# The q, k and v projections of a transformer block in Strassen's scheme, on eight cores

## The diff under test

The token tiles and the channels are split into 2 x 2 blocks, and so are 256 columns of weights (two blocks of 128 outputs times two halves of the channels). For each such block of weights, a unit makes seven products, each of 16 matmuls, in place of eight: four operands on the token side are sums of blocks (`s1` to `s4`), and four on the weight side (`t1w` to `t4w`), all made by VectorE in bf16; the results are put together in PSUM, in two float32 buffers and in the evictions. Tokens are taken in two halves of 1024: eight units of 512 columns of tokens and four of 256 for the first half, then four of 256 and ten of 512 for the second. The 4096 x 256 weights of a unit are loaded for each half, but for two loads that serve both. Two of the twelve blocks of the first half (512 of k's columns) stay plain products of 256 tokens, in the start. TensorE transposes the first eight tiles; the other eight are transposed by DMA into the places of the first half's operands, as those come free. v is now made transposed, stored to DRAM, and transposed back by DMA. The first half of k goes through DRAM. `wo` is cast in DRAM before it is loaded, and 18 of 32 casts of feed-forward weights move from the projections to the attention stage.

```diff
...
+LOADS = [("k", 0), ("k", 1), ("k", 2), ("k", 3), ("v", 0), ("v", 1), ("v", 2), ("v", 3),
+         ("q", 0), ("q", 1), ("q", 2), ("q", 3),
+         ("q", 1), ("q", 0), ("v", 3), ("v", 2), ("v", 1), ("v", 0),
+         ("k", 3), ("k", 2), ("k", 1), ("k", 0)]
+NL = len(LOADS)
...
+UNITS = [(j, (0, 1)) for j in range(2, 10)]
+UNITS += [(10, (0,)), (11, (0,)), (10, (1,)), (11, (1,)),
+          (11, (2,)), (10, (2,)), (11, (3,)), (10, (3,))]
+UNITS += [(j, (2, 3)) for j in range(12, NL)]
+NU = len(UNITS)
+KD = NU - 4
...
+P1, P6, P2, P5, P7, P3, P4 = range(7)
+PLAIN = [(0, 0), (0, 1), (4, 0), (4, 1), (1, 0), (1, 1), (0, 2), (4, 2), (1, 2),
+         (5, 0), (5, 1), (5, 2), (0, 3), (4, 3), (1, 3), (5, 3)]
...
+                def load_wa(j):
+                    g.dma_start(out=wr[set_of(j)][:, 0:2], in_=w_src(j, 0)
+                                ).then_inc(s_wa[set_of(j)].h, 16)
+                def load_wb(j):
+                    g.dma_start(out=wr[set_of(j)][:, 2:4], in_=w_src(j, 2)
+                                ).then_inc(s_wb[set_of(j)].h, 16)
+                def load_w(j):
+                    pj = max(i for i in range(j) if i != 1 and set_of(i) == set_of(j))
+                    pu = LAST_UNIT[pj]
+                    if pj == 0:
+                        g.wait_ge(s_pr.h, NPL)
+                        load_wa(j)
+                        load_wb(j)
+                        return
+                    g.wait_ge(s_T3.h, sums_of(pj) + 4)
+                    g.wait_ge(s_pr.h, made(pu, P2))
+                    load_wa(j)
+                    g.wait_ge(s_pr.h, made(pu, P3))
+                    load_wb(j)
...
+                nud = 0
+                for j in range(4, 12):
+                    load_w(j)
+                    if j in (5, 6, 7):
+                        t = j + 3
+                        g.wait_ge(s_tp.h, 4 * (t - 2))
+                        load_x(t)
+                    cast_ud(nud)
+                    nud += 1
...
+                for t in range(11, 16):
+                    g.wait_ge(s_tr[t - 11].h, 32)
                     load_x(t)
...
+                load_w(12)
+                load_w(13)
+                for j in range(14, NL):
+                    load_w(j)
+                    g.dma_start(out=wo_hh[j - 14], in_=wo_h[j - 14]).then_inc(s_wc.h, 16)
...
+                def t1_left(t, u, p):
+                    half, col = t % 4 // 2, t // 4 % 2 * 256 + t % 2 * 128
+                    sy.wait_ge(s_nv.h, t - 7)
+                    sy.wait_ge(s_pr.h, made(u, p))
+                    sy.dma_start_transpose(raw[half][0][:, :, col:col + 128],
+                                           xb[XSLOT[t]][:, 0:2048]).then_inc(s_tr[t - 8].h, 16)
...
+                for u in range(KD):
+                    if u == 9:
+                        t1_left(8, 9, P1)
+                        t1_left(9, 9, P1)
+                        t1_right(8, 9, P2)
+                        t1_right(9, 9, P2)
+                    store_c11(u)
+                    if u == 9:
+                        t1_left(10, 9, P5)
+                    if u == 11:
+                        t1_left(11, 9, P5)
+                        t1_right(11, 9, P4)
+                    store_c22(u)
+                    if u == 12:
+                        t1_left(13, 11, P1)
+                        t1_right(13, 11, P2)
+                    if u == 13:
+                        t1_left(14, 11, P5)
+                        t1_right(14, 11, P4)
+                    store_c12(u)
+                    if u == 9:
+                        t1_right(10, 9, P4)
+                    if u == 11:
+                        t1_left(12, 11, P1)
+                        t1_right(12, 11, P2)
+                    store_c21(u)
+                    if u == 13:
+                        t1_left(15, 11, P5)
+                        t1_right(15, 11, P4)
+                for i in range(8):
...
+                sy.wait_ge(s_pr.h, made(NU - 1, P6))
+                for f in range(8):
+                    sy.dma_start_transpose(v_sb[:, :, f * 128:(f + 1) * 128], vT_hh[f]
+                                           ).then_inc(s_vl.h, 16)
+                sy.wait_ge(s_wc.h, 16 * 8)
+                for cq in range(8):
+                    sy.wait_ge(s_pr.h, made(NU - 1, (P2, P5, P7, P3)[cq // 2]))
+                    sy.dma_start(out=wo_sb[:, cq, :, :],
+                                 in_=wo_hh[cq].rearrange("p (d m) -> p d m", d=8)).then_inc(s_wo.h, 16)
...
+                def product(u, bank, w, a, fresh):
+                    lo, n = cols(u)
+                    for ct in range(16):
+                        i = tn.matmul(ps_c[bank][:, 0:n], w[:, ct, :], a[:, ct, lo:lo + n],
+                                      start=(fresh and ct == 0), stop=(ct == 15),
+                                      skip_group_check=not fresh)
+                    i.then_inc(s_pr.h, 1)
...
+                for u in range(NU):
+                    j, gs = UNITS[u]
+                    first = u in (0, 12, 14)
+                    ss = {0: 0, 12: 6, 14: 14}.get(u, 0)
+                    tl = {12: 8, 14: 12}.get(u)
+                    tn.wait_ge(s_wa[set_of(j)].h, 16 * nth_in_set(j))
+                    if u == 0:
+                        tn.wait_ge(s_pl.h, NPL - 3)
+                    else:
+                        tn.wait_ge(s_c11.h, u)
+                    if tl:
+                        tn.wait_ge(s_tr[tl - 8].h, 32)
+                        tn.wait_ge(s_tr[tl - 7].h, 32)
+                    product(u, 0, b11(j), a11, True)
+                    tn.wait_ge(s_T3.h, sums_of(j) + 2)
+                    if first:
+                        tn.wait_ge(s_ss.h, ss + 4)
+                    if u == 0:
+                        tn.wait_ge(s_pl.h, NPL - 2)
+                    else:
+                        tn.wait_ge(s_u2.h, u)
+                    product(u, 1, t2w(j), s2, True)
+                    tn.wait_ge(s_s1.h, u + 1)
+                    product(u, 0, b21(j), a12, False)
+                    tn.wait_ge(s_T3.h, sums_of(j) + 3)
+                    if first:
+                        tn.wait_ge(s_ss.h, ss + (5 if u == 0 else 6))
+                    if u == 0:
+                        tn.wait_ge(s_pl.h, NPL - 1)
+                    else:
+                        tn.wait_ge(s_c12.h, u)
+                    product(u, 2, t1w(j), s1, True)
+                    if u == 0:
+                        tn.wait_ge(s_pl.h, NPL)
+                    else:
+                        tn.wait_ge(s_c21.h, u)
+                    product(u, 3, t3w(j), s3, True)
+                    tn.wait_ge(s_wb[set_of(j)].h, 16 * nth_in_set(j))
+                    if first:
+                        tn.wait_ge(s_ss.h, ss + (6 if u == 0 else 8))
+                    tn.wait_ge(s_u4.h, u + 1)
+                    product(u, 2, b22(j), s4, False)
+                    tn.wait_ge(s_T3.h, sums_of(j) + 4)
+                    if tl:
+                        tn.wait_ge(s_tr[tl - 6].h, 32)
+                        tn.wait_ge(s_tr[tl - 5].h, 32)
+                    tn.wait_ge(s_c22.h, u + 1)
+                    product(u, 3, t4w(j), a22, False)
...
+                def sum_s3(lo, n):
+                    v.tensor_tensor(out=s3[:, :, lo:lo + n], in0=a11[:, :, lo:lo + n],
+                                    in1=a21[:, :, lo:lo + n], op=ALU.subtract).then_inc(s_ss.h, 1)
...
+                def sum_t3(j):
+                    v.wait_ge(s_wb[set_of(j)].h, 16 * nth_in_set(j))
+                    v.tensor_tensor(out=t3w(j), in0=b22(j), in1=b12(j),
+                                    op=ALU.subtract).then_inc(s_T3.h, 1)
...
+                def make_u4(u):
+                    n = cols(u)[1]
+                    v.wait_ge(s_u2.h, u + 1)
+                    v.wait_ge(s_pr.h, made(u, P5))
+                    v.tensor_tensor(out=uv[:, 0:n], in0=ps_c[2][:, 0:n], in1=uu[:, 0:n],
+                                    op=ALU.add).then_inc(s_u4.h, 1)
...
+                def wide(u, j):
+                    make_u2(u)
+                    if u in (3, 4, 5):
+                        x_nmr(u + 5)
+                        norm_left(u + 5)
+                    make_u4(u)
+                    if j is not None:
+                        sum_t3(j)
+                        sum_t2(j)
+                    c22(u)
+                    if j is not None:
+                        sum_t1(j)
+                        sum_t4(j)
+                    c12(u)
+                    c21(u)
...
+                tiles_in(8, 10)
+                sum_s3(0, 128)
+                x_nmr(11)
+                norm_left(11)
+                make_u2(11)
+                x_stats(12, 0)
+                x_stats(12, 1)
+                make_u4(11)
+                x_stats(12, 2)
+                c22(11)
+                x_stats(12, 3)
+                x_aggr(12)
+                c12(11)
+                sum_s2(0, 128, 7)
+                x_nmr(12)
+                norm_left(12)
```

(244 more changed lines are left out.)

538 lines of the change are left out of this document (298 added, 240 removed).

## The program it belongs to

```python
# x: [8, 2048, 4096] float32; Wqkv: [4096, 3072]; Wo: [1024, 4096]
def attn(x, Wqkv, bqkv, Wo, bo):
    qkv = einsum('bsc,cf->bsf', x, Wqkv) + bqkv
    q, k, v = qkv.reshape(B, S, 3, 1024)[:, :, 0], [:, :, 1], [:, :, 2]
    a = softmax(einsum('bqd,bkd->bqk', q, k) / 32)
    return einsum('bqd,dc->bqc', einsum('bqk,bkd->bqd', a, v), Wo) + bo

x = x + layernorm(attn(layernorm(x), Wqkv, bqkv, Wo, bo))
x = x + layernorm(ffn(layernorm(x), up, down, perm))   # 16 groups: 256 -> 1024, gelu, 1024 -> 256
```

## The kernel as it stood

| | |
|---|---|
| time, median of 3 runs (lowest to highest) | 1664.21 us (1662.86 to 1665.18) |
| the profiled execution: its time / its span | 1662.62 us / 1660.8 us |
| spans of the eight cores | 1657.4 to 1660.8 us |
| TensorE matmul busy | 1601.5 us, 96% of the span |
| TensorE weight load busy (overlaps the matmuls) | 1089.7 us, 66% |
| VectorE / ScalarE / GpSimd busy | 624.0 / 616.0 / 176.6 us |
| chain that ended last, by engine | TensorE 96%, VectorE 2%, DMA 1%, issue 1% |
| its largest parts by source line | q and k products 27%, v products 13%, feed-forward 13% + 13%, output projection 13% |
| granted TensorE clock, mean of each core | 0.989 to 0.993 |

### One profiled run, no edit

The page is one execution under the profiler, slowest core; times in us unless marked ns, Lnnn a source line. Parts: engine busy times, 40 slices in busy tenths (PEclk is TensorE's granted clock), DMA queues, the critical chain, the costliest instruction groups (busy, mean ns, idle before and its releaser), DMA issues.

```text
span 1660.8 us, 28690 instructions; the slowest of 8 cores (1657.4 to 1660.8 us)
## 1 busy us (share of the span) xinstructions
PE 1601.5 (96%) x11296; PEld 1089.7 (66%) x11296; DVE 624.0 (38%) x1134; ACT 616.0 (37%) x730; POOL 176.6 (11%) x320
## 2 busy tenths in 40 slices
PE   2799999999999999999999999999999999999995
PEld 2469954788887444445444444444588888888884
DVE  6456500000000000004153471664655556656655
ACT  3235410000000000112244353443677767776775
POOL 4112000000000010000000010110101111211110
PEclk9899999999999999999999999999999999999998
DMA  9996196435864988695134361577996677668745
GB/s 145 162 152 106 30 159 107 81 59 82 122 89 81 145 111 118 157 159 97 32 68 105 89 145 52 126 193 178 283 286 187 182 195 187 182 196 186 191 130 211
DMA packets 168291, 231.02 MB, mean 139 GB/s; under 512 B 116096, under 2 KB 130304, under 8 KB 155776
## 3 DMA queue, kind: packets, MB, share of 16 engines
q0 software_dynamic: 35440, 148.92, 45.4%
q1 hardware_dynamic: 132720, 80.28, 20.2%
HBM read 232.30 MB, written 78.64 MB: 187 GB/s over the span
## 4 chain that ended last, share of the span: by engine, by line
PE 96%; DVE 2%; DMA 1%; issue 1%; ACT 0%; POOL 0%; POOLq 0%; DVEq 0%; ACTq 0%
PE ps_g L599 27%; PE ps_g L642 13%; PE ps_f L791 13%; PE ps_m L777 13%; PE ps_p L722 13%; PE ps_p L709 7%; PE ps_s L679 7%; PE ps_t L587 2%; DVE bnst L994 1%; DMA xb<-x 1%; DVE obl L1223 0%; DVE xb L1014 0%; PE ps_a L690 0%; POOL xb L318 0%; DVE h1T L1021 0%
## 5 line engine op out<-in xcount | busy, mean ns | idle before, releaser
L599 PE MATMUL ps_g<-h1T,ws 128*128 128x512 bf16 (+1 forms) x2528 | 449.1, 340 | 2.0 <-DVE h1T L1021 2.0
L599 PEld LDWEIGHTS ps_g<-h1T,ws 128*128 128x128 bf16 x2528 | 248.2, 98 | 199.6 <-issue 4.6
L948 ACT ACTIVATE midT<-ps_m 128x1024 bf16<-128x1024 f32 x256 | 248.2, 1021 | 117.0 <-PE ps_m L777 116.6
L777 PE MATMUL ps_m<-h2T,ud_sb 128*128 128x256 bf16 x2048 | 244.5, 273 | 0.5 <-ACT midT L948 0.5
L791 PE MATMUL ps_f<-ud_sb,midT 128*128 128x256 bf16 x2048 | 244.3, 273 | 0.0
L642 PE MATMUL ps_g<-wv,h1T 128*128 128x256 bf16 x2048 | 223.7, 273 | 0.0
L722 PE MATMUL ps_p<-wo_sb,oT 128*128 128x512 bf16 x1024 | 222.6, 379 | 0.0
L777 PEld LDWEIGHTS ps_m<-h2T,ud_sb 128*128 128x128 bf16 x2048 | 200.0, 98 | 24.4 <-issue 0.8
L642 PEld LDWEIGHTS ps_g<-wv,h1T 128*128 128x128 bf16 x2048 | 200.4, 98 | 23.4
L791 PEld LDWEIGHTS ps_f<-ud_sb,midT 128*128 128x128 bf16 x2048 | 200.4, 98 | 23.2
L722 PEld LDWEIGHTS ps_p<-wo_sb,oT 128*128 128x128 bf16 x1024 | 100.2, 98 | 120.8
(11 more groups left out here) (78 smaller groups left out, 971.1 us busy)
## 6 DMA issues: line engine op xcount, KB each, us to landing
out<-ob POOLq DMA_DIRECT2D x56, 512.0 KB, 4.1
xb<-x POOLq DMA_DIRECT2D x64, 256.0 KB, 14.8
x_scr<-u POOLq DMA_DIRECT2D x16, 1024.0 KB, 7.2
xf<-x_scr SPq DMA_DIRECT2D x16, 1024.0 KB, 8.6
ud_sb<-ud_scr SPq DMA_DIRECT2D x16, 1024.0 KB, 21.7
xq<-x_scr POOLq DMA_DIRECT2D x56, 256.0 KB, 5.6
u<-x POOLq DMA_DIRECT2D x13, 1024.0 KB, 11.2
ws<-wq POOLq DMA_DIRECT2D x8, 1024.0 KB, 32.6
```

The source lines that it names most:

```text
L599: i = tn.matmul(ps_g[n % 4][:, 0:width], ws[w][:, ct, :], h1T[cn][:, ct, lo:lo + width], start=(ct == 0), stop=(ct == CT - 1))
L777: i = tn.matmul(ps_m[h][:, mi, :], up_sb[gi][:, kt, mt, :], h2T[:, 2 * gi + kt, :], start=(kt == 0), stop=(kt == 1))
L948: s.activation(midT[gg % 2][:, 4 * h:4 * h + 4, :], ps_m[h][:], AF.Gelu).then_inc(s_gel.h, 1)
```

## A guess before measuring

The prediction took the projections to be bound by TensorE alone. From 1664 us it took 90 us of removed TensorE work and added 22 us of waits: 1596 us, range 1574 to 1630.

## Measured

New time over old: 1.0549, so slower.

The kernel became slower: 1.0549 times the time before, 95% interval 1.0531 to 1.0567, about 1755 us against 1663.86 us. (The median of all ten runs, 1779.01 us, holds disturbed ones; the ratio does not.) The prediction was 1596 us. The cores, which lay within 3.4 us of each other before, now end up to 87 us apart, and all have a lower mean clock of TensorE.

The account below looks back on a forecast made before the run.

Parts of the forecast that it names:

- The saving of 90 us on TensorE: Projections: 352 fewer matmuls of 512 columns, 76 us, and eight tiles' transposes, 14 us, all on the path.
- So the loads keep up: Projections: a unit of 512 columns lasts 24 us and needs 2 MB of weights, 13 us at the start's rate.
- Some 15 us, and about 5 us for tile 11: Change of halves: unit 14 waits some 15 us for tile 15's norm, turn and sums; unit 12 about 5 us.
- 2 us allowed: After the change of halves: later loads of v and wo may cost some more, within 22 us in all.
- the 22 us added: Whole kernel: all added waits, from the change of halves and the later loads of v and wo.
- I take the start as even: First 80 us: loads for the first product, some 90 us, against 72 us of TensorE work; no net change.
- The range, up to 1630 us: Whole kernel's time: 1574 to 1630 us around the predicted 1596 us.
- the 0.05 for slower: Whole kernel: chance 0.05 of being slower, against 0.93 for faster and 0.02 for within 0.2%.
- The counter-case, 1690 us: Projections: each of 26 units waits about 4 us for weights or evictions; with the halves' waits about 1690 us.

## Afterwards

### Why the prediction was wrong

The main cause of the slower kernel is DMA time: 18 casts of feed-forward weights lost the room in which they were hidden. The weights of the projections, read twice, bring 20 MB more (22 loads of 2 MB in place of 24 MB), about half of the new bytes (272.33 MB in place of 231.02 MB), and the 16 DMA engines are full over the projections: their share rose from 0.59 and 0.74 to 0.95 and 0.91 in the two stretches from 130 to 707 us. The 18 casts, which the kernel before hid there, were moved into the attention stage, where they held up the softmax's transposes and the loads of the residual. With these casts left out the kernel took 1689.86 us, 1.0152 times the time before, in place of 1.0549: they account for about 66 of the 91 us lost. With the casts put back into the projections it took 1772.61 us. With them there and three quarters of the second half's weight bytes left out, it took 1694.91 us, little more than without the casts. So the second reading takes the room that the casts need. The saving of 90 us of TensorE's work was paid for with new idle time of TensorE at five places, on the slowest core 61.3 us in the attention stage, 43.7 us at the change of halves (where the kernel passes from the first 1024 tokens to the second), 38.8 us at the first scores, 13.7 us in the start and 10.9 us between products. For the four places other than the attention stage, how much of the wait is DMA time was tried only in part.

**The saving of 90 us on TensorE: the work was right, the gain a little less.** 76 us of products and 14 us of transposes were to go. TensorE's busy time fell by 73.1 us. The 17 us between are, for the most part, work at the lower clock behind idle time. The matmuls of the scores, the attention's products and the output projection, the same in both kernels, took 458.1 us in place of 446.9 us; with the casts left out, and with them the waits there, the last two took 222.6 and 111.2 us, as before. At the change of halves (407 to 457 us on the slowest core) the granted clock averaged 0.74, and 16 matmuls of 256 columns took 3.4 to 3.6 us right after a wait, 1.91 us later, that is 1.2 and 2.4 GHz (start, us, what, idle time before it):

```profile
390.88 3.57 PE L780 MATMUL ps_c<-s,wr 128*128 128x256 bf16 x16 [14.37 <-DVE uv L1319]
...
396.21 1.91 PE L780 MATMUL ps_c<-a,wr 128*128 128x256 bf16 x16
...
456.41 3.42 PE L780 MATMUL ps_c<-s,wt 128*128 128x256 bf16 x16 [15.79 <-DVE s L1276]
```

The Trainium skill, "TensorE: Matmul & The Clock Gate", section "What's actually happening", says that an idle array falls to half rate; this trace agrees (3.57 against 1.91 us).

**"So the loads keep up": right for a unit, wrong for the stage.** The prediction set 2 MB of weights, 13 us, against a unit (the seven products of one block of weights) of 24 us, and stopped. Long stretches did run without a gap: 880 matmuls from 456.41 us took 169.43 us on the chain. Between others TensorE waited 10.9 us. But the bytes of the whole stage were not added up: 86 MB from 130 to 707 us, where there were 60 MB before. The sum per unit left out the casts, x, the casts of the output projection's weights, the stores and the turns.

**The moved casts: the step that failed.** The prediction named weights and turns and gave the 18 casts no term at all. The kernel without them is about 66 us faster, and TensorE's waits in the attention stage, 61.3 us on the slowest core, are gone with them. On that core ScalarE's exponentials waited 80.8 us for two softmax transposes by DMA, and TensorE for the transposes and for what the exponentials held up. The transposes stood this long in SyncE's own queue (start, us, what):

```profile
981.57 24.96 SPq L674 DMA_TRANSPOSE attnT<-probs  x1
1006.62 1.83 SPq L644 DMA_DIRECT2D qT<-q_scr  x1
1037.26 33.88 SPq L674 DMA_TRANSPOSE attnT<-probs  x1
```

Such an issue took 1.9 us in the median before. By queue, that core's DMA from 990 to 1110 us (packets, MB, share of 16 engines):

```profile
q1 hardware_dynamic: 4562, 1.15, 54.1%
q0 software_dynamic: 1717, 9.35, 51.1%
```

and core 2, where TensorE waited for neither transposes nor residual in the attention stage, in the same 120 us:

```profile
q0 software_dynamic: 2425, 13.44, 58.1%
q1 hardware_dynamic: 8519, 3.34, 13.4%
```

A packet of the hardware queue, which carries the transposes and SyncE's plain loads, took 0.541 x 16 x 120 / 4562 = 0.23 us on the slow core and 0.134 x 16 x 120 / 8519 = 0.03 us on the other. The Trainium skill, "DMA: Bandwidth & Descriptors", section "Queues, rings and completion order", says that an engine takes turns between its queues packet by packet. That fits small packets (1.15 MB / 4562, some 250 bytes) waiting behind large ones of a cast, but no run here shows the turns themselves, nor whether the casts do harm by their packets or by their bytes. On other cores the residual came late: on core 4 VectorE waited 35.9 us for two of its loads. Why it strikes one core and not another is open: the cores that lose most differ from run to run.

**"Some 15 us, and about 5 us for tile 11": the mechanism was right, the size was not.** The change of halves cost 43.7 us, not 20. The prediction took 5.0 us for a turn, from the softmax's transposes of before, and a tile takes two of these transposes; here the issue of one alone took up to 14.8 us. With the turns replaced by copies of an eighth of the bytes the waits on the turns nearly vanished (19 of 44 us), and 21 to 25 us stayed: waits for VectorE's sums, the end of a chain of load, statistics, norm and sums, of which the prediction had seen the last steps for tile 15.

**The first scores: 2 us allowed, 38.8 us lost.** Of the 22 us added, 20 were the change of halves, which left 2 us for the later loads of v and of the output projection's weights. Around the end of the products, up to the fifth tile of scores, the DMA engines have to move the tiles of q, all of v turned and 8 MB of the output projection's weights (14.7 MB on SyncE's queue), and the residual and the bias among 5.8 MB on GpSimd's: 20.5 MB from 700 to 805 us at 195 GB/s. The slowest core's SyncE queue there:

```profile
706.76 39.35 SPq L629 DMA_DIRECT2D qT<-q_scr  x4
746.21 26.08 SPq L633 DMA_TRANSPOSE v_sb<-vT_scr  x8
772.44 5.00 SPq L638 DMA_DIRECT2D wo_sb<-wo_scr  x8
777.53 23.70 SPq L644 DMA_DIRECT2D qT<-q_scr  x4
```

With the 8 MB on the other queue, or with the residual's loads held back and the casts and turns left out, the wait moved but its sum stayed (31 to 41 us by core; 28 to 39 us without the edit). With the casts put back into the projections, ahead of this place, it grew to 42 to 50 us. Reordering did not help; that fewer bytes in this place would was not tried.

**"I take the start as even": 13.7 us short.** TensorE waited 52.3 us there, against 38.6 us.

**The range, up to 1630 us, and the 0.05 for slower** left room for no more than some 30 us of further waits. The counter-case, 1690 us, named waits in each of the 26 units; the waits came in a few lumps at stage borders instead, and in the attention stage, which it did not name.

### What to carry to other kernels

Where TensorE is busy 96% of the time, the other engines and the DMA engines work in its shadow. A change that cuts its work and reads more bytes makes the shadow shorter and the work in it longer: add up the bytes of the whole stage, with everything that is hidden there, against its new length, before you count the saving. Work that is moved out of a full stage needs a price at the place where it lands, by the transfers that TensorE waits for there. When a wait only changes place under reordering, look to the bytes next.

### What the runs showed of the hardware

- A transpose by DMA of 512 KB that lands in 5.0 us (median before, 8.0 us at most) took up to 61.3 us beside casts from DRAM to DRAM (11.0 us at most, on any core, with these casts alone left out), and its issue held SyncE's queue for up to 33.9 us, so the load of a q tile behind it waited too.
- With casting loads the DMA engines were full (share 0.96 and 0.98 in the first 80 us) at 140 and 159 GB/s of written bytes; between 700 and 805 us, with 5.8 of 20.5 MB on the casting queue, they moved 195 GB/s, the two queues together at 93% of the engines' time.
- Right behind waits of 5.1 to 15.8 us, 16 matmuls of 256 columns took 3.4 to 3.6 us, and 1.91 us later on: new idle time in lumps took back some 17 of the 90 us that the products and transposes gave.
